# Recurrent tower on eight cores: the start-up reordered (one-row first delta, six weight loads, step 0's features alone, two path layers on ScalarE)

### What does this kernel compute?

```python
def step(prev_delta, xk):
    fk, k = xk
    d = jnp.where(k == 0, fk[:, DELTA_IDX], jax.lax.stop_gradient(prev_delta))
    fk = fk.at[:, DELTA_IDX].set(d)
    fe = _tower(fk[:, :N_FLAT], fw_in, fb_in, flat_blocks)   # 4 features, two residual blocks of 128x128
    pe = _tower(fk[:, N_FLAT:], pw_in, pb_in, path_blocks)   # 8 features, the same shape
    h = _leaky(jnp.concatenate([fe, pe], axis=-1) @ cw1 + cb1)
    delta = jax.nn.sigmoid(h @ cw2 + cb2)[:, 0]
    return (delta, delta)
xs = (jnp.swapaxes(feats, 0, 1), jnp.arange(n))
_, deltas = jax.lax.scan(step, jnp.zeros((batch,), feats.dtype), xs)
```

### What was edited?

- `first_delta` becomes a [32, 64] tile, zeroed by VectorE, of which a transfer fills row 0; TensorE multiplies it with a tile of ones into a bank of PSUM, which spreads it over 128 partitions. Before, one transfer wrote all 128 partitions.
- The weights come in six transfers: the first has two matrices (it had three), and the identity comes with the second.
- Before step 0 VectorE makes only step 0's two feature shares; those of steps 1 to 3 follow after `flat_in(0)`.
- The path's input layer goes ahead of the feature product on TensorE and ahead of the shares on VectorE.
- The path layers "1a" and "2a" of steps 0 and 1, and the copy of `x_1a` into `in_w`, go to ScalarE; the layers there are one activation with a bias in place of two VectorE operations.
- 2 constant products in place of 7 stand before the wait for the first weights.

```diff
@@ -23,10 +23,10 @@
 
 TILE = 64
 
-WARM_UP, WARM_WAIT = 6, 7
+WARM_UP, WARM_WAIT = 6, 2
 STORED_AT = [32, 64, 96, 120, 128]
 
-LOADS = [["fr1_w1", "identity", "pr1_w1"], ["fr1_w2", "pr1_w2"], ["fr2_w1", "pr2_w1"], ["fr2_w2", "pr2_w2"],
+LOADS = [["pr1_w1", "fr1_w1"], ["identity", "fr1_w2"], ["pr1_w2"], ["fr2_w1", "pr2_w1"], ["fr2_w2", "pr2_w2"],
          ["cw1_flat", "cw1_path", "cw2_repeated", "delta_w_rows"]]
 HIDDEN = sum(LOADS, [])
 COLUMNS = ["fr1_b1", "fr1_b2", "fr2_b1", "fr2_b2", "cb1", "cb2", "pr1_b1", "pr1_b2", "pr2_b1", "pr2_b2", "delta_w"]
@@ -92,7 +92,8 @@
         x_w_T = sb("x_w_T_sb", [HID, IN_ROWS])
         columns_sb = sb("columns_sb", [HID, len(COLUMNS)])
         column = {n: columns_sb[:, i:i + 1] for i, n in enumerate(COLUMNS)}
-        first_delta = sb("first_delta", [HID, ROWS])
+
+        first_delta, ones = sb("first_delta", [IN_ROWS, ROWS]), sb("ones", [IN_ROWS, HID])
         spread = sb("spread", [HID, len(SPREAD) * ROWS])
         bias = {n: spread[:, i * ROWS:(i + 1) * ROWS] for i, n in enumerate(SPREAD)}
 
@@ -137,7 +138,8 @@
          s_kept, s_stored) = (
             sem(n) for n in ("s_warm", "s_in_zeros", "s_x_zeros", "s_in_w", "s_x", "s_x_rest", "s_columns",
                              "s_x_w_T", "s_delta0", "s_first_sigma", "s_kept", "s_stored"))
-        s_first_x_mm, s_first_x = sem("s_first_x_mm"), sem("s_first_x")
+        s_first_x_mm, s_first_x, s_next_x, s_first_delta_mm, s_delta0_zeros, s_ones = (sem(n) for n in (
+            "s_first_x_mm", "s_first_x", "s_next_x", "s_first_delta_mm", "s_delta0_zeros", "s_ones"))
         s_loaded = [sem(f"s_loaded{i}") for i in range(len(LOADS))]
         loaded = {n: s for names, s in zip(LOADS, s_loaded) for n in names}
         s_delta_w, s_zeros_T, s_signs, s_signed, s_sized, s_spread, s_x_1a_mm, s_x_1a = (
@@ -158,11 +160,15 @@
         path_bias = {"1a": "pr1_b1", "1b": "pr1_b2", "2a": "pr2_b1", "2b": "pr2_b2"}
         path_old = {"1b": p_in, "2b": p_res1}
         path_output = {"in": p_in, "1a": p_mid, "1b": p_res1, "2a": p_mid, "2b": p_res2}
-        leaky_number = {what: m for m, what in enumerate([what for what in order if what[0] in path_output])}
+
+        on_scalar = [("1a", 0, 2), ("2a", 0, 2)]
+        leaky_number = {what: m for m, what in enumerate([what for what in order if what[0] in path_output and
+                                                             what not in on_scalar])}
         pair = {(layer, first + i): (layer, first, steps) for layer, first, steps in order for i in range(steps)}
 
         first_x_bank = banks[3][:, 0:FIRST_STEPS * ROWS]
         x_1a_bank = banks[2][0:IN_ROWS, 0:HID]
+        first_delta_bank = banks[4][:, 0:ROWS]
 
         block = ctx.enter_context(nc.Block())
 
@@ -187,17 +193,28 @@
 
         @block.gpsimd
         def _(pool):
+            pool.memset(ones[:, :], 1.0).then_inc(s_ones, 1)
             pool.memset(x_all[:, FIRST_X:], 0.0).then_inc(s_x_zeros, 1)
 
         @block.scalar
         def _(act):
             act.dma_start(in_w[0:IN_ROWS, 0:2 * HID], dram["inputs"]).then_inc(s_in_w, 16)
             act.dma_start(x_w_T[:, :], dram["x_w_T"]).then_inc(s_x_w_T, 16)
-            act.dma_start(first_delta[:, :], dram["delta0"].to_broadcast([HID, ROWS])).then_inc(s_delta0, 16)
+            act.wait_ge(s_delta0_zeros, 1)
+            act.dma_start(first_delta[0:1, :], dram["delta0"]).then_inc(s_delta0, 16)
             act.preload_act_table(ACT.Sigmoid)
 
             def leaky(dst, src):
                 return act.activation(dst, src, ACT.Prelu, bias=0.0, scale=1.0, alpha=NEG)
+
+            def path_layer(what):
+                layer, first, steps = what
+                n = number[what]
+                act.wait_ge(s_path_mm, n + 1)
+                act.wait_ge(s_path_read, n)
+                act.activation(ring(path_output[layer], first, steps), ps_path[n % PATH_BANKS][:, 0:steps * ROWS],
+                               ACT.Prelu, bias=column[path_bias[layer]], scale=1.0, alpha=NEG)\
+                   .then_inc(s_path_read, 1)
 
             act.wait_ge(s_delta_w, DELTA_COLUMNS)
             act.wait_ge(loaded["fr1_w1"], 16)
@@ -206,6 +223,9 @@
             act.activation(weight["most_1a"], weight["fr1_w1"], ACT.Identity, bias=0.0, scale=pos_size[:, :])\
                .then_inc(s_sized, 1)
 
+            act.wait_ge(s_x_1a_mm, 1)
+            act.activation(in_w[0:IN_ROWS, 2 * HID:], x_1a_bank, ACT.Copy, bias=0.0).then_inc(s_x_1a, 1)
+            path_layer(("1a", 0, 2))
             for name, of in SPREAD.items():
                 act.activation(bias[name], column[of].to_broadcast([HID, ROWS]), ACT.Copy, bias=0.0)\
                    .then_inc(s_spread, 1)
@@ -215,6 +235,8 @@
                 leaky(l_1a[:, :], z_1a).then_inc(s_l_1a, 1)
                 act.wait_ge(s_1b, k + 1)
                 leaky(res1[:, :], z_1b).then_inc(s_res1, 1)
+                if k == 0:
+                    path_layer(("2a", 0, 2))
                 act.wait_ge(s_2a, k + 1)
                 leaky(l_2a[:, :], z_2a).then_inc(s_l_2a, 1)
                 act.wait_ge(s_2b, k + 1)
@@ -228,6 +250,7 @@
 
         @block.vector
         def _(dve):
+            dve.memset(first_delta[:, :], 0.0).then_inc(s_delta0_zeros, 1)
             dve.memset(warm[:, :], 1.0).then_inc(s_warm, 1)
             for first, past in ((32, 64), (64, 128)):
                 dve.memset(x_all[first:past, 0:FIRST_X], 0.0).then_inc(s_in_zeros, 1)
@@ -256,9 +279,10 @@
                 dve.scalar_tensor_tensor(ring(path_output[layer], first, steps), total, NEG, total, ALU.mult, ALU.max)\
                    .then_inc(s_path_leaky, 1)
 
-            def planned(k, place, which=slice(None)):
-                for what in plan.get((k, place), [])[which]:
-                    path_layer(what)
+            def planned(k, place):
+                for what in plan[k, place]:
+                    if what not in on_scalar:
+                        path_layer(what)
 
             def features_share(products, first, steps):
                 dve.tensor_scalar(ring(minus_ring, first, steps), products, minus_one_by[:, :], below[:, :],
@@ -270,8 +294,10 @@
                     dve.wait_ge(s_first_sigma, 1)
                 else:
                     dve.wait_ge(s_delta, k)
-                if k < FIRST_STEPS:
+                if k == 0:
                     dve.wait_ge(s_first_x, 1)
+                elif k < FIRST_STEPS:
+                    dve.wait_ge(s_next_x, 1)
                 elif pair["x", k][1] == k:
                     dve.wait_ge(s_path_read, number[pair["x", k]] + 1)
                 dve.tensor_tensor(most_in[:, :], slot(k), ring(minus_ring, k), ALU.max).then_inc(s_most_in, 1)
@@ -308,17 +334,15 @@
             make(cb2_signed[:, :], column["cb2"], sign[:, :], ALU.mult)
             dve.wait_ge(s_zeros_T, 1)
             dve.tensor_copy(bias_1a_T[:, FEATS:FEATS + 1], column["fr1_b1"]).then_inc(s_delta_w, 1)
-            dve.wait_ge(s_delta0, 16)
-            dve.tensor_scalar(slot(0), first_delta[:, :], sign[:, :], below[:, :], ALU.mult, ALU.add)\
-               .then_inc(s_first_sigma, 1)
+            path_layer(("in", 0, 2))
             dve.wait_ge(s_delta_w, DELTA_COLUMNS)
             dve.wait_ge(s_first_x_mm, 1)
-            features_share(first_x_bank, 0, FIRST_STEPS).then_inc(s_first_x, 1)
-            path_layer(("in", 0, 2))
-            dve.wait_ge(s_x_1a_mm, 1)
-            dve.tensor_copy(in_w[0:IN_ROWS, 2 * HID:], x_1a_bank).then_inc(s_x_1a, 1)
+            features_share(first_x_bank[:, 0:ROWS], 0, 1).then_inc(s_first_x, 1)
+            dve.wait_ge(s_first_delta_mm, 1)
+            dve.tensor_scalar(slot(0), first_delta_bank, sign[:, :], below[:, :], ALU.mult, ALU.add)\
+               .then_inc(s_first_sigma, 1)
             flat_in(0)
-            path_layer(("1a", 0, 2))
+            features_share(first_x_bank[:, ROWS:], 1, FIRST_STEPS - 1).then_inc(s_next_x, 1)
             planned(0, AFTER_1A)
             planned(0, AFTER_1B)
             dve.wait_ge(loaded["cw2_repeated"], 16)
@@ -356,7 +380,11 @@
                 if layer in path_input:
                     pe.wait_ge(loaded[path_weight[layer]], 16)
                     src = ring(path_input[layer], first, steps)
-                    pe.wait_ge(s_path_leaky, leaky_number[path_before[layer], first, steps] + 1)
+                    before = (path_before[layer], first, steps)
+                    if before in on_scalar:
+                        pe.wait_ge(s_path_read, number[before] + 1)
+                    else:
+                        pe.wait_ge(s_path_leaky, leaky_number[before] + 1)
                 else:
                     src = x_of(first, steps)
                     if (first + steps) * ROWS > FIRST_X:
@@ -383,8 +411,12 @@
             pe.wait_ge(s_in_w, 16)
             pe.wait_ge(s_x, 16)
             pe.wait_ge(s_in_zeros, 4)
+            path_layer(("in", 0, 2))
```

(5 more changed lines are left out.)

### What did one profiled run look like?

How to read it: one execution, slowest core, us unless ns; L and a number is a source line. 1 busy time by engine, 2 the same in 40 slices (tenths; PEclk the granted TensorE clock), 3 DMA queues, 4 the chain that set the end, 5 groups by cost and what they waited for, 6 DMA issues and landing times.

```text
span 558.2 us, 21437 instructions; the slowest of 8 cores (553.9 to 558.2 us)
## 1 busy us (share of the span) xinstructions
PE 489.8 (88%) x9241; PEld 358.3 (64%) x9241; DVE 326.8 (59%) x1172; ACT 199.5 (36%) x903; POOL 6.7 (1%) x5
## 2 busy tenths in 40 slices
PE   6888888888888888888888888888888888888887
PEld 3666666666666666666666666666666666666665
DVE  5766556556555555655655665665665665565541
ACT  2233333333333333333333333333333333333333
POOL 4000000000000000000000000000000000000000
PEclk9899999999999999999999999999999999999999
DMA  5000000000000000000000000000000000000000
GB/s 101 3 3 2 3 1 2 3 3 2 4 2 2 4 2 2 2 2 2 4 3 2 3 2 3 3 1 2 2 3 4 2 3 2 2 2 2 3 3 1
DMA packets 1377, 2.80 MB, mean 5 GB/s; under 512 B 562, under 2 KB 1106, under 8 KB 1268
## 3 DMA queue, kind: packets, MB, share of 16 engines
q1 hardware_dynamic: 948, 1.36, 1.2%
q10 hardware_dynamic: 336, 0.08, 0.1%
HBM read 1.40 MB, written 0.03 MB: 3 GB/s over the span
## 4 chain that ended last, share of the span: by engine, by line
PE 59%; DVE 17%; ACT 16%; issue 6%; DMA 1%; ACTq 0%; DVEq 0%
PE ps_path L343 13%; PE ps_1b L343 11%; PE ps_head L343 11%; PE ps_1a_2b L343 10%; PE ps_out L343 8%; DVE f_in L281 7%; PE ps_2a L343 6%; ACT l_2a L200 5%; ACT sigma L225 5%; ACT l_head L200 5%; DVE most_in L277 5%; DVE rest_in L278 5%; DMA first_delta<-delta 1%; PE ps_path L371 0%; DVE minus_ring L264 0%
## 5 line engine op out<-in xcount | busy, mean ns | idle before, releaser
L253 DVE TENSOR_SCALAR p_sum<-ps_path,columns_sb 128x128 f32<-128x128 f32 x128 | 44.8, 350 | 57.9 <-PE ps_path L343 57.9
L277 DVE TENSOR_TENSOR most_in<-sigma,minus_ring 128x64 f32<-128x64 f32 x128 | 28.8, 225 | 64.6 <-ACT sigma L225 64.6
L343 PE MATMUL ps_out<-l_head,sized_w 128*64 128x64 f32 x512 | 43.1, 247 | 26.3 <-ACT l_head L200 26.3
L343 PE MATMUL ps_1a_2b<-sigma,sized_w 128*64 128x64 f32 x512 | 42.9, 246 | 13.2 <-ACT sigma L225 0.3
L343 PEld LDWEIGHTS ps_out<-l_head,sized_w 128*64 128x64 f32 x512 | 25.4, 135 | 44.1 <-ACT l_head L200 43.9
L343 PEld LDWEIGHTS ps_1a_2b<-sigma,sized_w 128*64 128x64 f32 x512 | 25.4, 134 | 43.3 <-ACT sigma L225 43.2
L343 PE MATMUL ps_1a_2b<-l_2a,hidden_w 128*64 128x64 f32 x512 | 43.0, 246 | 11.4
L343 PE MATMUL ps_path<-p_mid,hidden_w 128*64 128x128 f32 x512 | 51.6, 278 | 1.2 <-issue 0.6
L200 ACT ACTIVATE l_1a<-ps_1a_2b 128x64 f32<-128x64 f32 x128 | 28.8, 225 | 66.3 <-PE ps_1a_2b L343 66.3
L250 DVE SCALAR_TENSOR_TENSOR p_sum<-ps_path,columns_sb,p_res 128x128 f32<-128x128 f32 x64 | 22.4, 350 | 47.3 <-PE ps_path L343 47.3
L343 PE MATMUL ps_1b<-f_in,hidden_w 128*64 128x64 f32 x512 | 43.0, 246 | 8.1
(11 more groups left out here) (87 smaller groups left out, 1041.2 us busy)
## 6 DMA issues: line engine op xcount, KB each, us to landing
x_all<-x SPq DMA_DIRECT2D x1, 390.0 KB
hidden_w<-hidden SPq DMA_DIRECT2D x3, 128.0 KB, 6.6
hidden_w<-hidden SPq DMA_DIRECT2D x1, 256.0 KB, 7.4
hidden_w<-hidden SPq DMA_DIRECT2D x1, 192.0 KB, 6.6
x_all<-x SPq DMA_DIRECT2D x1, 64.0 KB, 2.0
out<-delta SPq DMA_DIRECT2D x3, 8.0 KB
in_w<-inputs ACTq DMA_DIRECT2D x1, 32.0 KB, 2.2
first_delta<-delta ACTq DMA_DIRECT2D x1, 32.0 KB, 6.8
```

What stands on the lines that cost most here:

```text
L253: biased = dve.tensor_scalar(total, products, column[path_bias[layer]], None, ALU.add)
L277: dve.tensor_tensor(most_in[:, :], slot(k), ring(minus_ring, k), ALU.max).then_inc(s_most_in, 1)
L343: last = pe.matmul(dst[at:at + TILE, :], w[:, at:at + TILE], src, start=start, stop=True, skip_group_check=True)
```

### What were the times without the change?

| | us |
|---|---|
| median of 3 runs | 558.93 (558.27 to 559.66) |
| the profiled execution | 560.02 |
| its span on the slowest core (core 1) | 558.2 |
| spans of the 8 cores | 553.9 to 558.2 |

### What was predicted before the run?

The change acts only on the first 20 us, bound by waits for transfers, then VectorE's order of work. Gains 1.0 - 0.4 - 0.3 + 0.5 + 0.9 = 1.7 us take 558.9 to 557.2 us, range 554.4 to 559.4.

### What happened to the run time?

New time over old: 0.9945, so faster.

The changed kernel took 555.87 us (median of 4 runs, 555.25 to 556.42) against 558.94 us for the kernel before beside it (558.27 to 559.66): a ratio of 0.9945, 95% interval 0.9927 to 0.9962. It is 3.1 us faster. Its four runs lie within 1.2 us of each other, where 46 later runs of the kernel before lie between 556.94 and 562.73 us. The profiled execution took 555.62 us.

The account below looks back on a forecast made before the run.

Parts of the forecast that it names:

- The step that failed: At the start-up's weight loading: a smaller first transfer should land perhaps 0.5 us sooner.
- a separate term: TensorE's clock: if no core drops to half clock, the time falls to about 555 us.
- this case: No core drops to half clock: about 555 us, from the 2.6 us between spans of cores 1 and 7.
- The feared way to a slower kernel: TensorE before the weights land: idleness lowers late cores' clock, costing 2.6 us more, 560.7 us; chance of slower 0.11.
- The copy of x_1a: Before step 0's first layer: the copy moves from VectorE to ScalarE, at about 9.1 us, some 1.0 us sooner.
- ScalarE's longer list: On ScalarE before its first activation: more work there gives back about 0.4 us.
- The identity in the second transfer: At the start-up's weight loading: the identity, coming with the second transfer, may add 0.3 us.
- Step 0 itself: In step 0: later layers on ScalarE and the lighter VectorE give some 0.9 us more.
- 1.2 us was forecast: Start-up and step 0, reordering terms: copy 1.0 us, less 0.4 for ScalarE's list and 0.3 for the identity, plus 0.9.

Follow-up runs that it names:

- the loading side alone: Kernel before with the first delta as one row spread by a product, six loads in the new order, 2 constant products for 7: 556.52 us, ratio 0.9945.
- the moved work alone: Changed kernel with old first-delta transfer, five loads and 7 constant products; step 0's features alone, path input first, copy and path layers on ScalarE stay: 557.76 us.

### Why was the prediction right in direction and range, and where it was wrong?

The forecast was 557.2 us, a gain of 1.7 us, with 554.4 to 559.4 us as range; the kernel took 555.87 us, a gain of 3.1 us (ratio 0.9945, 0.9927 to 0.9962).

**The main cause.** The kernel before filled the first delta by one transfer that read the same 256-byte row of DRAM 128 times, on all 8 cores at once, each core its own row. While it ran, the transfers of some cores, the weights on the other queue among them, came slowly: 55 and 103 GB/s in the two microseconds from 5 us on the slowest core, against 265 and 276 GB/s on the slowest core of the changed kernel. The first weights were used at 6.06 to 8.42 us depending on the core; in the changed kernel at 5.17 to 5.81 us. Two runs show it. With only the source laid out as 128 equal rows, so that packets and sizes stay and nothing else changes, the kernel before took 556.64 us, a ratio of 0.9943 (0.9924 to 0.9963), as large a gain as the whole change. With only the old transfer put back, the changed kernel took 558.99 us, a ratio of 0.9988 (0.997 to 1.0006): nothing is left of the gain that can be measured on the slowest core (the mean core keeps 1.2 us of it, 554.15 against 555.38 us). The Trainium skill, in "DMA: Bandwidth & Descriptors", section "Queues, rings and completion order", says that a transfer's semaphore increment lands only after every earlier write of that DMA engine, across its queues. No run here shows whether that plays a part. The delta and the first weights, on two queues, let their readers start at 8.47 and 8.30 us on the slowest core of the kernel before, but at 8.49 and 7.46 us on its core 7. Why repeated reads of one row are slow, why they were so on four cores of the eight in the profiled execution, and whether one core alone would suffer from them, no run here shows either.

**The step that failed.** The prediction let the first weights land "perhaps 0.5 us sooner" and put that down to a smaller first transfer. They came 2.85 us sooner (used at 8.34 us before and at 5.49 us after, on the slowest core of each), and the size of the first transfer was not the reason: with the delta as one row and the first weight transfer still 192 KB, all cores had them by 6.32 us. Of the 2.85 us, 1.34 us reached the first product that needs them (8.30 us before, 6.96 us after), since TensorE was busy until then with the delta's product and two constant ones. The delta's own landing, 6.79 us after its issue for 32 KB, stood in front as a wait; it should have been read also as the load that slowed the others.

**The clock.** The prediction held it as a separate term: core 1, at a mean clock of 0.993, had a span 2.6 us longer than core 7 at 1.000, and without such a fall the time would be about 555 us. No core of the changed kernel fell in its 4 executions, and the time was 555.87 us. But the 2.6 us are not all the clock's. Step 0's first activation began at 11.12 us on core 1 and at 11.14 us on core 7, and its sigmoid at 18.02 and 16.77 us, so the half clock (1.2 GHz) cost 1.25 us. By the last sigmoid (556.24 and 553.61 us) the difference had grown to 2.63 us, over steps in which both cores ran almost wholly at a granted clock of 1.00, and no run explains that half. So it is in part luck that the forecast for this case lay so near: it took all of the 2.6 us for the clock, and left out most of the gain from the earlier landing.

In the kernel before a core with a mean clock of 0.996 or less was there in 39 of 46 executions; such cores had a mean span of 557.81 us and those at 0.999 or more 554.81 us, and these 3.0 us hold a late landing too. Early weights end the long falls but not all of them. With 128 rows in the kernel before, all cores had their weights by 6.21 us, and still each of the 4 executions had a core at 0.997, one of which is seen at 0.50 from 13 to 14 us; with the loading side alone it was 6 executions of 10. Only the kernels with both the one-row delta and the moved work had none at 0.997 or less, in 10 executions (4 of the changed kernel, 6 with 7 constant products). Filling the wait with 12 constant products in place of 7 did not help (ratio 0.9987, a core at 0.996 or less in 6 of 10 executions), since TensorE also idles after a late delta, behind VectorE's list. The Trainium skill's "TensorE: Matmul & The Clock Gate", section "What's actually happening", describes the clock as throttled by default and released by activity; the traces agree in that each fall looked at here came after stretches in which TensorE had idled, at least in part. The reverse does not hold: on core 7 of the kernel before TensorE idled for 1.99 us ahead of 10.32 us, and its clock stayed at 1.00.

**The feared way to a slower kernel** was that five fewer constant products would let the clock fall. It did not show, as the weights were there before even the two products ended (5.49 and 6.96 us on the slowest core); putting the five back in the changed kernel gave 557.54 us and a start of x_1a's product about 1 us later. Where the weights stay late the fear may be sound: with the old transfer back and 2 products a core was at 0.996 or less in 9 of 10 executions, with the old transfer and 7 products beside the moved work in 3 of 10. These two kernels differ in the split of the weight loads as well, so the products are not shown to be the reason.

**The other terms.** The copy of x_1a was to come 1.0 us sooner after the weights: 1.11 us. ScalarE's longer list was to give back 0.4 us: 0.18 us. The identity in the second transfer was to cost 0.3 us: nothing, the two products of x_1a follow each other by 0.24 us before and after; with the old transfer back in the changed kernel the second waited up to 1.48 us. Step 0 itself was to gain 0.9 us: 0.63 us at equal clock. So the reordering brought about 1.6 us where 1.2 us was forecast, and it shows in the mean core: with the moved work alone (the transfer, the five loads and the 7 products as before) the mean span was 554.10 us against 555.51 us. But the metric is the slowest of 8 cores: alone it gave 557.76 us with executions from 555.98 to 560.85 us. What it adds to the time once the landing is fixed is not settled: the kernel before with 128 rows and the changed kernel have the same ratio. At the start it does show: step 0's sigmoid began at 14.28 to 15.48 us with 128 rows and at 12.83 to 13.98 us in the changed kernel, and the mean spans are 554.06 and 552.75 us; the two did not run side by side.

### What carries over to other kernels?

Do not fill partitions by a transfer that reads one short DRAM row over and over while other transfers are waiting: load the row once and spread it by a product, or store it repeated. Both ended the late landings here. Where the metric is the slowest core, read the start of every core, not of one; a cause that hits some cores is worth more than the same mean time taken from all. Against the kernel before beside each, the 128 rows took 1.3 us off the mean core and 3.3 us off the slowest, the moved work alone 1.5 and 2.3 us. A transfer that shows as a late landing may be the one that delays the rest, so compare the GB/s of the stretch between cores before charging it to bytes.

### What did the hardware show that was not expected?

- Reading one 256-byte row 128 times per core on 8 cores came with 55 to 137 GB/s over all of the core's transfers for 3 us on the slowest core, from 5 to 8 us; with the same bytes from 128 rows the slowest core had 287 and 304 GB/s in the first two of these.
- The granted clock column does not show everything. In the changed kernel with 7 constant products core 6 is listed at 1.000, yet those products took 3.17 us for 7 where core 1 of the kernel before has 1.69 us, x_1a's product took 0.64 us where others have 0.41 us, and its span was 556.0 us, the longest. A product of the same shape took 0.64 us at a granted clock of 0.50 as well (from 9.26 us on core 1, with the old transfer back in the changed kernel), so a count by the listed clock is a lower bound, and durations of equal products say which of the two levels the engine ran at:

```profile
6.28 3.17 PE L421 MATMUL ps_1b<-warm 128*128 128x512 bf16 x7
...
9.38 0.64 PE L424 MATMUL ps_2a<-hidden_w,x_w_T_sb 128*32 128x128 f32 x2
```
